# Recurrent layer's last slots: finished groups handled one sum later, the last group in two halves

## The edit

In the drain slots `finish` of a group comes one slot later on VectorE, behind the next group's sum and ahead of its mix; the transposes come behind the update gate's second half on TensorE. The last group's new state is no longer made by GpSimd: VectorE mixes and adds it in two halves of 256 columns. Each half is turned into its own PSUM bank (6 and 5), finished and stored by its own 128 KB DMA.

```diff
+    HALF_BANKS = [6, BACK]
     def ended_before(j, back):
-        return ended_at(j - back)
+        s = j - back - SLOTS * ROUNDS
+        return Ended(ROUNDS, s + 1, s) if s >= 0 else ended_at(j - back)
...
+        def last_back():
+
+            last, half = last_ended(), GROUP // 2
+            for k, bank in enumerate(HALF_BANKS):
+                pe.wait_ge(half_ready, k + 1)
+                if bank == BACK:
+                    pe.wait_ge(out_ready, last.count - 1)
+                for g in range(half):
+                    done = nc.tensor.transpose(P[:, bank, g * 128:(g + 1) * 128],
+                                               t["h0T"][:, last.first + k * half + g, :], t["ident"][:, :])
+                done.then_inc(half_back, 1)
...
-            if ended is not None:
+            if ended is not None and j < SLOTS * ROUNDS:
                 back(ended)
...
             if one:
                 gate(one.Z, 1, one.step, tp[one.s], stop=True).then_inc(z_psum, 1)
             remaining(j)
+            if j == SLOTS * ROUNDS + STREAMS - 1:
+                last_back()
+            elif j >= SLOTS * ROUNDS:
+                back(ended)
...
+                if now.count == SLOTS * ROUNDS:
+                    return
                 pool.wait_ge(mixed, now.count)
...
+        def last_mix(two):
+
+            dve.wait_ge(cand_ready, two.count)
+            dve.wait_ge(zc_ready, two.count)
+            dve.wait_ge(zh_ready, two.count)
+            half = GROUP // 2
+            for k in range(2):
+                cols = slice(k * half * NODES, (k + 1) * half * NODES)
+                v.tensor_tensor(r[two.s][:, cols], r[two.s][:, cols], zc[two.s][:, cols], ALU.mult).then_inc(half_mixed, 1)
+                dve.wait_ge(half_mixed, k + 1)
+                v.tensor_tensor(t["h0T"][:, bass.ds(two.graph + k * half, half), :],
+                                r[two.s][:, cols].rearrange("p (g n) -> p g n", g=half),
+                                zh[two.s][:, cols].rearrange("p (g n) -> p g n", g=half), ALU.add).then_inc(half_ready, 1)
+
+        def last_finish():
+            last, half = last_ended(), GROUP // 2
+            for k, bank in enumerate(HALF_BANKS):
+                dve.wait_ge(half_back, k + 1)
+                for g in range(half):
...
+                done.then_inc(half_out, 1)
...
-            if two:
+            if two and two.count == SLOTS * ROUNDS:
+                last_mix(two)
+            elif two:
                 dve.wait_ge(cand_ready, two.count)
...
-            if ended is not None and ended.count > GROUPS - STREAMS:
-                finish(ended)
+            if j == SLOTS * ROUNDS + STREAMS - 1:
+                last_finish()
...
-            if ended is not None and ended.count > GROUPS - STREAMS:
-                store(ended)
+            if j == SLOTS * ROUNDS + STREAMS - 1:
+                last, half = last_ended(), GROUP // 2
+                for k in range(2):
+                    sp.wait_ge(half_out, k + 1)
+                    sp.dma_start(io["out"][bass.ds(last.first + k * half, half)].rearrange("g n d -> n g d"),
+                                 out[last.buffer][:, k * half:(k + 1) * half, :]).then_inc(stored[last.buffer], 16)
```

More of the change, by code:

```diff
@@ L1448, in gru_layer @@
     out_ready = sem("out_ready")
+    half_mixed = sem("half_mixed")
+    half_ready = sem("half_ready")
+    half_back = sem("half_back")
+    half_out = sem("half_out")
     stored = [sem(f"stored{s}") for s in range(STREAMS)]
@@ L1489, in ended_at, with last_ended @@
         return Ended(p, i, 0) if 0 < p < ROUNDS and i > 0 and s == 1 else None
+    def last_ended():
+        return Ended(ROUNDS, STREAMS, STREAMS - 1)
     def ended_before(j, back):
-        return ended_at(j - back)
+        s = j - back - SLOTS * ROUNDS
+        return Ended(ROUNDS, s + 1, s) if s >= 0 else ended_at(j - back)
     def group(p, s):
@@ L1668, in finish @@
             last.then_inc(out_ready, 1)
+        def last_mix(two):
[15 more added lines that the diff above has]
+                for g in range(half):
+                    n = k * half + g
+                    done = v.scalar_tensor_tensor(out[last.buffer][:, n, :], P[:, bank, g * 128:(g + 1) * 128],
+                                                  t["mask"][:, bass.ds(last.first + n, 1)],
+                                                  t["x"][:, last.first + n, :], ALU.mult, ALU.add)
+                done.then_inc(half_out, 1)
         def slot(at, s, ended, j):
@@ L1717, in slot @@
                 store(ended_before(j, 1))
-            if ended is not None and ended.count > GROUPS - STREAMS:
-                store(ended)
+            if j == SLOTS * ROUNDS + STREAMS - 1:
[4 more added lines that the diff above has]
+                                 out[last.buffer][:, k * half:(k + 1) * half, :]).then_inc(stored[last.buffer], 16)
         slots(sp, slot)
         sp.wait_ge(stored[0], 16 + 16 * (GROUPS - STREAMS + 1))
-        for s in range(1, STREAMS):
+        for s in range(1, STREAMS - 1):
             sp.wait_ge(stored[s], 16)
+        sp.wait_ge(stored[STREAMS - 1], 32)
     return Programs(sync=sync, gpsimd=gpsimd, tensor=tensor, scalar=scalar, vector=vector, start=start, parts=parts)
```

## What the kernel has to compute

```python
for l in range(weight.shape[0]):              # 5 steps
    m = jnp.einsum('bnd,de->bne', h, weight[l])
    agg = jnp.einsum('bij,bid->bjd', A, m)    # A = (adj != 0)
    gi, gh = agg @ w_ih.T + b_ih, h @ w_hh.T + b_hh
    r = sigmoid(i_r + h_r); z = sigmoid(i_z + h_z)
    n = tanh(i_n + r * h_n)
    h = (1.0 - z) * n + z * h
...
x = x + h * nodemask[..., None]
```

## Where the time went without the edit

| what | us |
|---|---|
| median of 3 runs | 652.4 (651.42 to 653.29) |
| profiled execution, own time | 651.48 |
| its span | 649.3 |
| TensorE busy in 635 to 640 | 4.97 of 5.00 |
| TensorE busy in 640 to 645 | 0.97 of 5.00 |
| VectorE busy in 640 to 645 | 3.29 of 5.00 |
| ScalarE tanh or sigmoid (L1627), mean of 80 | 0.812 |
| GpSimd new state (L1650), mean of 80 | 1.270 |
| VectorE mix (L1687), mean of 80 | 0.705 |
| last DMA issued | 646.5 |
| stores, issue to landing | 2.3 to 2.5 |

### One profiled run, no edit

The page is one execution under the profiler, slowest core; times in us unless marked ns, Lnnn a source line. Parts: engine busy times, 40 slices in busy tenths (PEclk is TensorE's granted clock), DMA queues, the critical chain, the costliest instruction groups (busy, mean ns, idle before and its releaser), DMA issues. The chain is left out here.

```text
span 649.3 us, 14511 instructions
## 1 busy us (share of the span) xinstructions
PE 609.8 (94%) x5068; PEld 391.4 (60%) x5068; DVE 574.0 (88%) x1384; ACT 520.2 (80%) x964; POOL 402.8 (62%) x363
## 2 busy tenths in 40 slices
PE   2877999999999999799999999999999999999995
PEld 1566887878888888555544455555455555555552
DVE  3478988888998888878898999999999999999995
ACT  2566998999999999667877887877877877877874
POOL 3354677778888776745766655655655655555554
PEclk9888999999999999999999999999999999999998
DMA  7201010101010000112232333433333433333432
GB/s 152 66 18 49 19 49 19 49 19 50 19 51 28 24 18 3 34 36 48 58 57 49 66 64 67 82 78 70 65 63 69 82 82 66 66 81 68 82 80 67
DMA packets 114696, 35.91 MB, mean 55 GB/s; under 512 B 87680, under 2 KB 114624, under 8 KB 114624
## 3 DMA queue, kind: packets, MB, share of 16 engines
q1 hardware_dynamic: 113424, 34.79, 25.2%
q10 hardware_dynamic: 1200, 0.20, 0.2%
HBM read 9.80 MB, written 4.19 MB: 22 GB/s over the span
## 5 line engine op out<-in xcount | busy, mean ns | idle before, releaser
L1650 POOL TENSOR_TENSOR h0T<-r,zh 128x512 f32<-128x512 f32 x80 | 101.6, 1270 | 142.6 <-DVE r L1687 142.3
L52 PE MATMUL psum<-h_parts,gru_w 128*128 128x512 f16 x720 | 183.0, 380 | 2.9 <-DVE r L1691 2.8
L52 PE MATMUL psum<-t_parts,gru_w 128*128 128x512 f16 x720 | 181.5, 379 | 0.0
L52 PEld LDWEIGHTS psum<-h_parts,gru_w 128*128 128x128 f16 x720 | 69.9, 98 | 85.6 <-DVE r L1691 16.1
L1644 POOL TENSOR_TENSOR zh<-z,h0T 128x512 f32<-128x512 f32 x80 | 101.8, 1273 | 11.2 <-ACT z L1622 11.2
L52 PEld LDWEIGHTS psum<-t_parts,gru_w 128*128 128x128 f16 x720 | 66.8, 98 | 66.4 <-DVE t_parts L1674 6.9
L1619 ACT CAST t_parts<-psum 128x512 f16<-128x512 f32 x80 | 46.9, 586 | 62.2 <-PE psum L52 62.1
L1532 DVE CAST h_parts<-h0T 128x512 f16<-128x512 f32 x80 | 79.9, 999 | 3.0 <-POOL h0T L1650 3.0
L1627 ACT ACTIVATE r<-r,gates_b 128x512 f32<-128x512 f32 x80 | 65.0, 812 | 9.5 <-DVE r L1678 6.7
L712 POOL TENSOR_TENSOR prob<-prob,row_max 128x512 f32<-128x512 f32 x64 | 64.5, 1040 | 12.2 <-DVE row_max L1259 11.6
L1622 ACT ACTIVATE z<-psum,gates_b 128x512 f32<-128x512 f32 x80 | 62.3, 778 | 5.8 <-PE psum L52 0.9
(11 more groups left out here) (145 smaller groups left out, 1123.8 us busy)
## 6 DMA issues: line engine op xcount, KB each, us to landing
x_all<-in_x SPq DMA_DIRECT2D x16, 256.0 KB, 4.0
adj<-in_adj SPq DMA_DIRECT2D x16, 256.0 KB, 3.0
out_x<-y SPq DMA_DIRECT2D x14, 256.0 KB, 2.5
h_nodes<-h_parts SPq DMA_TRANSPOSE x80, 3.1
out_x<-zT SPq DMA_DIRECT2D x2, 256.0 KB, 2.3
gw<-in_L_gnn_weight SPq DMA_DIRECT2D x1, 320.0 KB, 5.7
W<-in_L_gnn_W SPq DMA_DIRECT2D x2, 128.0 KB, 2.7
wi<-in_L_gnn_w_ih SPq DMA_DIRECT2D x1, 192.0 KB, 7.1
```

The costliest lines, as they stand in the source:

```text
L52: return nc.tensor.matmul(out, lhsT, rhs, start=start, stop=stop)
L1650: pool.tensor_tensor(state(now), by_graph(r[now.s][:, :]), by_graph(zh[now.s][:, :]), ALU.add)\
```

## Expected

TensorE bounds the recurrent layer until about 640 us, then the last group's latency chain. 0.7 us from the earlier last finish plus about 0.4 from the store give 1.1 us (0.17%): 651.3 us, range 650.3 to 652.4.

## On the chip

| | before | changed |
|---|---|---|
| median, us | 651.86 (20 runs, 648.36 to 653.86) | 649.26 (20 runs, 646.52 to 651.99) |
| profiled execution, own time, us | 651.48 | 651.85 |
| its span, us | 649.3 | 649.7 |

What follows compares the result with a forecast made beforehand.

Steps and rivals of the forecast that it cites:

- All else should keep its time: Whole kernel: only the last group's latency chain, some 9 us long, is touched; everything else was to take unchanged time.
- The finish off the chain, the tanh 0.7 us earlier: Last group: moving a 1.12 us finish ends the sum about 0.95 us earlier; tanh starts near 640.9 instead of 641.6.
- GpSimd's `z*h` as the new limit of the mix, 0.5 us: Last group's mix: z*h becomes the later input, ready near 641.95, so the mix begins 0.5 us earlier than 642.44.
- Four half operations at about 0.42 us: Last group on VectorE: they replace the 0.69 us mix and GpSimd's 1.30 us addition, ending near 643.6; state was ready at 644.6.
- The last group's two halves follow at once: VectorE's end: both halves' finishes directly follow the group before last's, from 644.7 to 645.75; last finish ended at 646.47 before.
- Half a store, 0.4 us less, "if the store ahead has drained": Final store: half the bytes, where 256 KB takes some 0.85 us at 292 GB/s; about 0.4 us less, on that condition.
- The rival, half operations that cost as whole ones: Last group: halves cost nearly full time and wait, the group before last's finish adds on; 652.8 us, no separate chance given.

Runs made afterwards that it cites:

- A variant of the change whose drain was 12.25 us: Against the changed kernel, the last group's second half is turned into free PSUM bank 7; 646.87 against 650.45 us for the kernel before, ratio 0.9948.

## Afterwards

### Why the prediction was right and wrong

What the change does to the end of the kernel was forecast nearly right, at 1.1 us for 0.8 to 1.3 measured. The time itself was missed, 649.26 us for 651.3 (range 650.3 to 652.4), because the forecast took the time of everything ahead of the change as fixed.

**"All else should keep its time": the step that failed.** The forecast subtracted the gain of the last 13 us from one median of three runs, 652.4 us. Of the 2.0 us by which it missed, 0.5 lie in that median, which was 651.86 over 20 runs, and 1.5 in the gain, 2.6 us in this comparison for 1.1. Ahead of the change the same instructions take a time of their own in each execution. Two traces of the identical changed kernel reached the recurrent layer at 283.0 and 277.9 us; the granted TensorE clock was 0.68 in the first and 1.00 in the second between 40 and 50 us. The medians of the kernel before were 651.86, 649.88 and 650.45 us in three series. The changed kernel's were 649.26, 648.39 and 648.82. The Trainium skill ("TensorE: Matmul & The Clock Gate", section "What's actually happening") says that the gate's window runs freely, so that the same kernel starts with a different number of slow matmuls from run to run, and puts the penalty of this ramp below 1% of a typical span. The traces agree that the time on the slow clock changes from run to run, but here it does so in stretches up to 280 us as well; the 5.1 us between two executions are 0.8% of 650.

**The main cause of the measured outcome** is the shorter drain, with scatter on top in the first comparison. Measured from the last group's reset and candidate gates to the end of the span, the kernel before took 13.15 us, and 13.61 where its last four transposes fell on TensorE's half clock, 1.2 instead of 2.4 GHz (its work and order unaltered, only four idle semaphores declared); the changed kernel took 12.33, 12.32 and 12.33. That is 0.8 or 1.3 us. The 1.3 us are the comparison at a like clock: in the three traces of the changed kernel the clock fell 6.3 to 7.1 us behind the gates, ahead of the last transposes. So it did in the trace with 13.61 us, at 7.3, while in the one with 13.15 us it fell only at 9.5, behind them. With the order alone changed the drain was 12.92 us, with the halves alone 12.84, both with the last transposes on the half clock, so each part brings 0.7 to 0.8 us by itself.

All 44 runs of the changed kernel together average 649.10 us and all 72 of before 650.80 (one at nearly double the time left out): 1.7 us, with a 95% interval of 0.7 either way from standard deviations of 1.77 and 1.72. Of the first 2.6 us, 0.9 us thus did not last. Comparing executions of a like mean granted clock takes out most of the scatter. At 0.984 to 0.985 nine of the work before (the kernel itself and the one with four idle semaphores) spanned 645.7 to 646.3 us, mean 646.1, and nine of the changed kernel 644.4 to 645.1, mean 644.8: 1.3 us, within 0.2. At 0.987 to 0.988 it is 1.2 us, within 0.5 (34 runs against 26), and at 0.976 to 0.982 it is 0.9 us, within 0.8 (18 against 9). Weighted by their runs that is 1.2 us, within 0.3. This is what the drain gives at a like clock. The rest of the 1.7 us goes with how the runs of each kernel fell on the clocks, or with the first series of before, whose clocks are not on record.

So the runs do not ask for a gain ahead of the drain, but a few tenths of a microsecond there aren't excluded. Four idle semaphores alone showed none (ratio 1.0004, 0.9978 to 1.0031). A variant of the change whose drain was 12.25 us came out 3.6 us faster in 7 runs, mostly because four of the seven had a mean clock of 0.985, at which spans are short in every kernel; there it spanned 644.6 us, 0.2 less than the changed kernel. That the clocks fell so by chance alone is not shown. No kernel with a fixed clock ahead of the drain was made, and that would be the test.

**The finish off the chain, the tanh 0.7 us earlier: right.** This step put the finish of an earlier group behind the last group's sum. The forecast had that sum 0.95 us earlier, but the tanh only 0.7, since `z` and `zc` come first on ScalarE. Counted from the gates the sum started 3.75 us behind them, and 4.75 before; the tanh 4.78, and 5.47 before. With the order alone put in, the mix came 0.7 us earlier, too.

**GpSimd's `z*h` as the new limit of the mix, 0.5 us: right.** The first half mix was released by it and started 5.80 us behind the gates; the whole mix before started 6.31 behind them.

**Four half operations at about 0.42 us: right.** They took 0.42 to 0.43 us and the last ended 7.48 us behind the gates, as forecast. Half the columns cost more than half the time, 0.42 against 0.69 us for 512, and still 1.68 us on VectorE alone beat the 2.2 us from the old mix's start to the end of GpSimd's addition. The Trainium skill ("VectorE: DVE Perf Modes", section "The TRN2 errata — SBUF-src ops pay a fixed extra latency per instruction") gives (N+151)/0.96 ns for an fp32 addition of two tensors with N columns, measured as 691 ns at 512; by it I estimate 424 ns at 256. The trace agrees, for the products as for the additions.

**"The last group's two halves follow at once": mis-sized by 0.35 us.** The forecast had the last finish follow the one before without a gap. But the second half is turned into the PSUM bank that the group before last still holds, so its two transposes waited for that group's finish, and 0.14 + 0.67 us stood between the two finishes, of which the first half's finish covered only a part. The last finish ended 9.97 us behind the gates, not 9.6. With the second half in a free bank it ended at 9.54.

**Half a store, 0.4 us less, "if the store ahead has drained": right in size, for a mixed reason.** From the last finish's end to the span's end it took 2.81 us before and 2.36 now, 0.45 less. (The forecast's 0.85 us for 256 KB at 292 GB/s should read 0.90, which makes the half 0.45.) But the condition named is nearly broken: the stores of the last two groups, 512 KB, follow each other with hardly a gap. With the last finish 0.43 us earlier, by the free bank, the end moved by 0.08 us.

**The rival, half operations that cost as whole ones: did not occur.** Its condition did not hold, at 0.42 us for a half and 0.69 for a whole one. The second part of it, the finish of the group before last coming on top, was real: with the halves alone it stood on the chain with 1.05 us, and the last finish ended only 0.3 us earlier than before at a like clock (10.48 against 10.80 us behind the gates), and 0.14 later than in the trace of before with fast transposes.

### What to carry to other kernels

When a change acts on the last per cent of a kernel, lay the traces on each other at the last instruction that both have in common and measure from there; here that gave the same 12.3 us three times, while the medians of one kernel moved by 2 us between series. Check that the clock is the same in the two pieces that are compared: 0.46 of the 13.6 us hung on it. Where TensorE's clock goes up and down in sparse stretches ahead of the change, a dozen runs don't resolve 0.2%, and an interval from one series can miss the lasting value; runs of a like mean clock compare better. At the end of a kernel, take work off the chain (the finish moved behind the next sum brought 0.7 us), and look at the stores before shortening the last computation further.

### What the runs showed of the hardware

- The granted clock in stretches where TensorE is busy 70 to 96% of the time differs from execution to execution: between 40 and 50 us it was 0.68 in one and 1.00 in another of the same program. Between 247 and 282 us the eight traces fall in two groups: the three with the clock at 0.91 from 260 to 280 us reached the recurrent layer 1.64 us later, counted from 247 us, than the five with 1.00.
- The same four fp32 transposes at the kernel's end took 0.67 us at a granted clock of 1.00 and 1.13 us at 0.50; their engine had been idle for 2.9 us in both cases. The clock fell 9.5 us behind the start of the last reset and candidate gates in one trace, and 6.3 to 7.3 us behind it in seven.
- Three stores, of 256, 128 and 128 KB, ran as one flow, at first at 286 to 291 GB/s and at 178 to 239 towards its end. Finishing the computation for the last of them 0.43 us earlier was worth 0.08 us.
